# The deviations of the second and third norm in the attention stage: a power on GpSimd instead of a logarithm and an exponential on ScalarE

### What does this kernel compute?

```python
x = x + _layernorm(attention(_layernorm(x)))          # second norm: the one on the attention's output
u = _layernorm(x)
t = u * rsqrt(mean(u * u) + 1e-5) * norm_scale        # third norm: what the router and the experts get
logits = t @ gate_w + gate_b                          # top 2 of 8 experts per token
x = x + _layernorm(u + moe(t))
# _layernorm(x) = (x - mean) / sqrt(var + 1e-5)
# attention: projections, a convolution over time, and for each of 16 heads
#   S = S * exp(g_t) + k_t v_t^T beta_t ;  o_t = q_t S     (a scan over the 512 tokens)
```

### What does the change do?

ScalarE keeps the sums of squares of both norms. For the second norm their scale now goes into the Square. GpSimd computes both deviations: add (or multiply and add) the epsilon, then raise to -0.5. ScalarE's two table loads at L850 and L810 go. In GpSimd's turn the second deviation of batch k-1 comes first, the third one between the second and the third query product.

```diff
@@ -347,6 +347,7 @@
             square = at("square", [P, 2, C, P], BF16)
             ss2 = at("ss2", [P, C])
             rs2, tsc, tb = at("rs2", [P, C]), at("tsc", [P, C]), at("tb", [P, C])
+            var2, var3, minus_half = at("var2", [P, C]), at("var3", [P, C]), at("minus_half", [P, C])
             RT = 4
             tr = at("tr", [P, RT, C, TOP, W])
             tTs = at("tTs", [P, T])
@@ -373,7 +374,7 @@
             s_mask, s_pos, s_slot, s_route = sem("s_mask"), sem("s_pos"), sem("s_slot"), sem("s_route")
             s_copy = [sem(f"s_copy{r}") for r in range(RT)]
             s_sent = [sem(f"s_sent{r}") for r in range(RT)]
-            s_w1 = sem("s_w1")
+            s_w1, s_half = sem("s_w1"), sem("s_half")
             B_C0, B_C1, B_K, B_D, B_N, B_O, B_W, B_T = bank
             FIRST, LAST = -2, NB + 2
             now = slice(K - 1, K - 1 + T)
@@ -756,15 +757,11 @@
 
                     def second_norm(b):
                         act.wait_ge(s_wo, b + 1)
+                        after(act, s_rs2, b)
                         for c in range(C):
                             last = act.activation(square[:, 0, c], B_W[:, c * P:(c + 1) * P], ACT.Square,
-                                                  accum_out=ss2[:, c:c + 1])
+                                                  scale=D ** -0.5, accum_out=ss2[:, c:c + 1])
                         last.then_inc(s_ss2, 1)
-                        act.wait_ge(s_ss2, b + 1)
-                        after(act, s_x1, b)
-                        act.activation(rs2[:], ss2[:], ACT.Ln, scale=1.0 / D, bias=EPS_LN_AT).then_inc(s_l2, 1)
-                        act.wait_ge(s_l2, b + 1)
-                        act.activation(rs2[:], rs2[:], ACT.Exp, scale=-0.5).then_inc(s_rs2, 1)
 
                     def third_norm(b):
                         act.wait_ge(s_x1, b + 1)
@@ -773,12 +770,6 @@
                             last = act.activation(square[:, 1, c], X[:, n, :], ACT.Square, bias=NEGM[:, n:n + 1],
                                                   accum_out=SSQ3[:, n:n + 1])
                         last.then_inc(s_ss3, 1)
-                        act.wait_ge(s_ss3, b + 1)
-                        after(act, s_t, b)
-                        act.activation(tsc[:], SSQ3[:, b * C:(b + 1) * C], ACT.Ln, scale=(1.0 + EPS_RMS) / D,
-                                       bias=EPS_T_AT).then_inc(s_l3, 1)
-                        act.wait_ge(s_l3, b + 1)
-                        act.activation(tsc[:], tsc[:], ACT.Exp, scale=-0.5).then_inc(s_tsc, 1)
 
                     def tokens(b):
                         act.wait_ge(s_tb, b + 1)
@@ -806,8 +797,6 @@
                     for k in range(FIRST, LAST + 1):
                         b1, b2, e = k + 1, k + 2, k - 1
                         if valid(b1):
-                            if valid(e):
-                                act.preload_act_table_set(SILU_SET)
                             keys(b1)
                             queries(b1)
                             key_squares(b1)
@@ -846,8 +835,6 @@
                             act.preload_act_table_set(SILU_SET)
                             values_of(b2)
                         if valid(k):
-                            if valid(b2):
-                                act.preload_act_table_set(LOG_SET)
                             second_norm(k)
                         if valid(b1):
                             query_squares(b1)
@@ -856,9 +843,26 @@
 
                 @blk.gpsimd
                 def _(pool):
+                    pool.memset(minus_half[:], -0.5).then_inc(s_half, 1)
+                    pool.wait_ge(s_half, 1)
+
+                    def second_deviation(b):
+                        pool.wait_ge(s_ss2, b + 1)
+                        after(pool, s_x1, b)
+                        pool.tensor_scalar(var2[:], ss2[:], EPS_LN, None, ALU.add).then_inc(s_l2, 1)
+                        pool.wait_ge(s_l2, b + 1)
+                        pool.tensor_tensor(rs2[:], var2[:], minus_half[:], ALU.pow).then_inc(s_rs2, 1)
+
+                    def third_deviation(b):
+                        pool.wait_ge(s_ss3, b + 1)
+                        after(pool, s_t, b)
+                        pool.tensor_scalar(var3[:], SSQ3[:, b * C:(b + 1) * C], (1.0 + EPS_RMS) / D, EPS_RMS * EPS_LN,
+                                           ALU.mult, ALU.add).then_inc(s_l3, 1)
+                        pool.wait_ge(s_l3, b + 1)
+                        pool.tensor_tensor(tsc[:], var3[:], minus_half[:], ALU.pow).then_inc(s_tsc, 1)
+
                     def shift(b):
                         pool.wait_ge(s_tsc, b + 1)
-                        after(pool, s_t, b)
                         pool.tensor_tensor(tb[:], NEGM[:, b * C:(b + 1) * C], tsc[:], ALU.mult).then_inc(s_tb, 1)
 
                     def query_product(b, v):
@@ -884,10 +888,13 @@
 
                     for k in range(FIRST, LAST + 1):
                         e = k - 1
+                        if valid(e):
+                            second_deviation(e)
                         if valid(k):
                             query_product(k, 0)
                             query_product(k, 1)
                         if valid(e):
+                            third_deviation(e)
                             shift(e)
                         if valid(k):
                             for v in range(2, HD):
```

### What does the profiler show before the change?

How to read it: one execution, slowest core, us unless ns; L and a number is a source line. 1 busy time by engine, 2 the same in 40 slices (tenths; PEclk the granted TensorE clock), 3 DMA queues, 4 the chain that set the end, 5 groups by cost and what they waited for, 6 DMA issues and landing times. The chain is left out here.

```text
span 809.7 us, 13472 instructions
## 1 busy us (share of the span) xinstructions
PE 631.0 (78%) x3532; PEld 407.3 (50%) x3532; DVE 562.2 (69%) x1271; ACT 525.4 (65%) x1317; POOL 471.2 (58%) x489
## 2 busy tenths in 40 slices
PE   2258999989899899999996400599999999963784
PEld 2023444444354444444442300488889888852563
DVE  4338779889878898888897222477778777741665
ACT  3154899989889899889883300365656555642665
POOL 4003345597776977678587572077777676770333
PEclk9988999999999999999995755699999999985999
DMA  7704455444654445565444112123333333307922
GB/s 199 235 0 105 104 117 118 96 98 107 138 137 112 99 100 135 130 144 125 98 109 112 50 49 73 54 81 93 101 92 92 91 89 94 97 24 200 269 77 78
DMA packets 79050, 87.57 MB, mean 108 GB/s; under 512 B 10169, under 2 KB 54876, under 8 KB 78978
## 3 DMA queue, kind: packets, MB, share of 16 engines
q1 hardware_dynamic: 70274, 69.79, 34.8%
q0 software_dynamic: 8704, 16.93, 7.2%
HBM read 25.69 MB, written 24.28 MB: 62 GB/s over the span
## 5 line engine op out<-in xcount | busy, mean ns | idle before, releaser
L867 POOL TENSOR_TENSOR Sv<-Sv,qs 128x512 f32<-128x512 f32 x128 | 158.5, 1270 | 100.8 <-DVE Sv L543 95.2
L1163 POOL DMA_INDIRECT expert_results<-yw,G x144 | 145.9, 1014 | 90.3 <-ACT yw L1145 46.7
L875 POOL DMA_INDIRECT routed_rows<-tr,slot x128 | 123.9, 968 | 61.9 <-issue 35.7
L543 DVE TENSOR_TENSOR_SCAN Sv<-bank,kv 128x512 f32<-128x512 f32 x128 | 146.0, 1201 | 1.5
L449 PE MATMUL bank<-Sv,red 128*128 128x512 f32 x256 | 133.6, 628 | 15.4 <-POOL Sv L867 14.6
L1129 ACT ACTIVATE thi<-bank,ns 128x256 f16<-128x256 f32 x72 | 34.1, 474 | 93.5 <-PE bank L984 93.5
L1020 PE MATMUL bank<-w,hid 128*128 x576 | 87.6, 288 | 0.0
L392 PE MATMUL bank<-xhi,wchi 128*128 128x512 f16 x192 | 75.2, 391 | 7.2 <-ACT vs L680 4.4
L994 PE MATMUL bank<-thi,w1hi 128*128 128x256 f16 x288 | 79.5, 276 | 0.0
L995 PE MATMUL bank<-thi,w1lo 128*128 128x256 f16 x288 | 79.4, 276 | 0.0
L996 PE MATMUL bank<-tlo,w1hi 128*128 128x256 f16 x288 | 79.3, 275 | 0.0
(11 more groups left out here) (207 smaller groups left out, 1320.3 us busy)
## 6 DMA issues: line engine op xcount, KB each, us to landing
kv<-vw SPq DMA_DIRECT2D x128, 256.0 KB, 5.4
G<-routed_rows SPq DMA_DIRECT2D x72, 130.0 KB, 2.1
Y<-expert_results SPq DMA_DIRECT2D x32, 256.0 KB, 5.0
tr<-tr SPq DMA_DIRECT2D x16, 256.0 KB, 2.7
out_dram<-O SPq DMA_DIRECT2D x16, 256.0 KB, 2.3
expert_results<-yw,G POOLq DMA_INDIRECT x144, 2.3
routed_rows<-pad SPq DMA_DIRECT2D x16, 130.0 KB, 3.5
w<-in_L_ffn_mlp_w_dram SPq DMA_DIRECT2D x1, 2048.0 KB, 12.7
```

Of the source, the lines that this page charges most:

```text
L543: dve.tensor_tensor_scan(Sv[:, v], B_D[:], kv[:, v], 0.0, ALU.mult, ALU.add).then_inc(s_scan, 1)
L867: pool.tensor_tensor(Sv[:, v], Sv[:, v], qs[:, b % 2], ALU.mult).then_inc(s_qS, 1)
L875: pool.indirect_dma_start(rows, bass.IndirectOffsetOnAxis(ap=slot[:, g % 2, h * C + c, k:k + 1], axis=0), tr[:, r, c, k, :], None).then_in ...
L1163: pool.indirect_dma_start(results, bass.IndirectOffsetOnAxis(ap=G[:, t % DEPTH, h, P + 1:W].bitcast(I32), axis=0), yw[:, t % RING, h], Non ...
```

### What were the times without the change?

| what | value |
|---|---|
| time, median of 3 runs | 814.03 us (813.15 to 815.73) |
| profiled execution: its own time / its span | 811.63 us / 809.7 us |
| busy over the span: PE, DVE, ACT, POOL | 631.0, 562.2, 525.4, 471.2 us |
| query products (L867), mean of one | 1270 ns |
| scans (L543), mean of one | 1201 ns |
| a table load of ScalarE (L810, L819, L846, L850), mean | 1283 ns |
| the four small activations (L765, L767, L778, L781), means | 297, 205, 297, 205 ns |
| start of the six query products (v = 2 to 7) in turns 3, 5, 7, 9, 11, 13, 15 | 145.58, 194.76, 245.42, 294.37, 342.04, 389.96, 437.63 us |

### What was expected?

The prediction took a loop through GpSimd's queue and VectorE's update to set the attention stage's pace: +22 us for turns with scatters, -6 for the first three, +5 at the end, sum +21; forecast 836 us, range 824 to 850.

### What happened to the run time?

Change in run time: +4.4%.

| | before | after |
|---|---|---|
| time, median | 814.88 us (813.15 to 816.1, 4 runs) | 850.39 us (850.34 to 852.21, 4 runs) |
| ratio, 95% interval | | 1.0443 (1.0417 to 1.0469) |
| profiled execution: time / span | 811.63 / 809.7 us | 852.21 / 850.4 us |
| busy PE, DVE, ACT, POOL | 631.0, 562.2, 525.4, 471.2 us | 644.7, 562.7, 472.2, 512.4 us |

A forecast was written before the change was run, and what follows sets the result against it.

The forecast's parts named there:

- The direction: Whole kernel: the change makes it slower, chance 0.87, against 0.09 for faster and 0.04 for the same.
- the loop: Attention stage: GpSimd's queue, second deviation, update, kv products, scans, query products, scatters again; 53.5 us per pair, later 50.9.
- the gain of the first three turns: First three turns, without scatters: about 2 us gained in each, together -6 us.
- The main cause: GpSimd's order: second deviation behind eight scatters and an expert's weight half; VectorE's update would wait over 4 us.
- ScalarE's freed 3.7 us per turn: ScalarE, attention stage: two table loads and four small activations with their gaps go, about 3.7 us per batch.
- strongest way to the other side: GpSimd's wait is absorbed elsewhere; half of ScalarE's 3.7 us comes through in fifteen turns, about 786 us; faster: chance 0.09.
- the deviation at 0.8 us: GpSimd, ahead of VectorE's update: second deviation about 0.8 us, estimated from small operations, the power in no row.
- allowed 0.4 us a turn: GpSimd's power: up to 0.4 us more per turn if it is slow, on top of the +21 us sum.
- the pairs of turns: First scatter to last turn: 53.5 us per pair, later 50.9, against about 49.6 and 47.7 before; about +22 us.
- The end of the stage: Attention stage's end: the last batch's deviations stand ahead of the next scatters instead of beside them, +5 us.

### Why the prediction had the cause and missed the size

The prediction was 836 us with a range of 824 to 850; measured were 850.39 us. The direction and the loop were right. The sum was too small by 14 us against the median, and by 20 us in the traced pair of executions, from which the terms below are read (40.9 us at the end of the attention stage, where 21 were forecast). One step was wrong in kind, the gain of the first three turns (7 us). The largest term was mis-sized, that of the turns with scatters (12 us). The last 1 us lies ahead of the first turn. A turn is the pipeline's step by one batch; from turn 3 on it has scatters.

**The main cause, as forecast.** The second deviation stands in GpSimd's order behind eight scatters (about 10 us) and, in turns 3 to 8, behind an expert's weights (1.3 us). Behind turn 7 the sums of squares were there at 276.5 us, GpSimd was free at 281.5, and VectorE's update, which stands ahead of six of the next eight scans, waited 5.29 us. That is one of the long ones: between 100 and 440 us these waits come to 33.0 us in 12 turns, from 0.3 to 5.4 us; before there was one, of 0.4 us. That closes a loop: GpSimd's queue, deviation, update, products of kv, scans, query products, and again the queue. Experiments bear it out. With the second deviation alone put back on ScalarE, its two table loads with it, the kernel took 815.39 us, 1.0036 of the kernel before, so 92% of the loss is gone although the third deviation stayed on GpSimd. With the weights' 1.3 us moved from ahead of the second deviation to behind it and nothing else changed, the kernel took 843.27 us, 6 us less than the changed kernel by the ratios.

**The step that failed: a gain of about 2 us in each of the first three turns, -6 us together.** It took ScalarE's freed 3.7 us per turn as partly on the path. These turns came out 1 us longer (from 69.4 to 70.5 us between the starts of the last six query products in turns 0 and 3), as VectorE now waited about 0.3 us for the power in each. The start of turn 0 was 1.0 us later; it was 1.1 us later also with no second deviation in the kernel, so that is not its work, and what it is stays open. ScalarE was nearly full, but it was not what a turn waited for. In the kernel before, the first of the removed loads (260.44 to 261.72 us) ran beside VectorE's product and two scans, and VectorE reached the update with hardly a pause (0.4 us in 14 turns):

```profile
259.88 1.21 DVE L562 TENSOR_TENSOR kv<-kv,bank 128x1024 f32<-128x1024 f32 x1
261.18 2.34 DVE L543 TENSOR_TENSOR_SCAN Sv<-bank,kv 128x512 f32<-128x512 f32 x2
263.48 1.12 DVE L577 SCALAR_TENSOR_TENSOR X<-bank,rs,X 128x128 f32<-128x128 f32 x4
```

The clean test left the second deviation out, kept both loads saved and added nothing to another engine. It took 813.41 us, 1.0004 of the kernel before (0.999 to 1.0018), and 69.2 us for those three turns. The 3.7 us are worth nothing here, with GpSimd's queue in the way or without it. ScalarE's time became waits for VectorE, in one turn 1.70 us for the update and 1.80 us for the products of kv. The prediction's strongest way to the other side, half of that time coming through in fifteen turns (786 us), falls with it.

**A term mis-sized: the deviation at 0.8 us.** It took 1.39 us from the start of its first operation to the update (281.57 to 282.96), of which the power alone is 1.04 us, a term that stood in no row of the kernel before. The power of the second deviation, all 16 of them (ns, minimum/median/maximum):

```profile
L854 POOL TENSOR_TENSOR rs<-var,minus_half x16: 1038/1042/1047, 93.4 to 495.4; 128x4 f32<-128x4 f32 x16
```

That is 0.6 us more in each of twelve turns, 7 us. The prediction named this and allowed 0.4 us a turn for it, outside its sum. With the power replaced by a multiplication the kernel took 837.31 us, 12 us less by the ratios.

**The largest miss, the pairs of turns: +22 us forecast, +34.1 measured.** Forecast were 53.5 us for a pair in turns 3 to 9 and 50.9 later; measured were 55.7 and 53.0 on average ((314.72 - 147.59)/3 and (473.77 - 314.72)/3). Over the six pairs that is 13 us more than the forecast pairs (12 us more than the +22 us in the sum). 7 are the deviation's length. About 1.6 us are turn 7, where the logits came late and the scatters waited 4.85 us for their slots, where turns 3, 5, 9, 11 and 13 show 3.2. 1.7 us are turns 10 and 14, where GpSimd was free before the squares were there and waited 1.03 and 0.70 us. In these three turns TensorE ran at the lower of its clock levels around the start of the six products, and the logits came 7.9 to 8.5 us behind that start, where they came 6.3 us behind it in turns 1 to 6, 9 and 11 to 13, at the higher level; that these 3.3 us are the clock's was not tested alone. The rest, about 2 us, is small gaps that the sum left out.

**The end of the stage.** Forecast were +5 us for the last batch's deviations, which stand ahead of the next scatters; measured were +4.7 us.

**What the loop is worth beyond the wait.** One more reading of the loop was corrected. Moving the deviation among the scatters, so that VectorE waited 0.33 us, still left 843.61 us. The squares of a batch depend on GpSimd's own last query product, 9.6 us earlier, so GpSimd either makes the deviation late, behind its scatters, or stops for the squares among them (1.51 us in turn 7) and is late with the next products. That either way GpSimd is in the loop twice is argued from the order of the operations; one such place was tried. With the second deviation off GpSimd the pairs are back: 49.1 us between turns 7 and 9 with it on ScalarE, 49.3 with it left out, 49.0 before and 56.8 in the changed kernel. Not tried was half the scatters with all else kept.

### What carries over to other kernels?

A small operation moved to another engine costs what stands ahead of it in that engine's program order, and not only its own length (here about a third of the loss): look up in the trace when its input is ready and when the new engine is free, turn by turn, and whether a later operation of the same engine leads back to that input. An engine that is busy nine tenths of a stretch need not set its pace; before crediting freed time, look for the wait of the others on exactly the operations that go earlier, and where there is none, credit nothing. A clean bound takes one run: leave the moved operation out and see whether the rest gains anything.

### What did the runs show of the hardware?

A power of GpSimd on 128x4 elements took 1.01 to 1.04 us, where its product of the same size took 0.20 us and its sum 0.23 us. On ScalarE the logarithm and the exponential of the same values took 0.30 and 0.20 us once the tables were there.

A table load took 1.28 us, and the two removed ones 2.57 us per turn. The Trainium skill ("ScalarE: Activation LUTs", rules for kernel authors) budgets about 2.7 us for every switch of table set; here one switch was one load of 1.28 us, with the next activation 0.02 us behind it (260.44 + 1.28 = 261.72, and 261.74), and the measured one counts.

A sum and product of VectorE on 128x4 elements in SBUF, put ahead of the update in place of the deviation, took 0.14 to 0.17 us in seven turns. In three turns it began inside the first of GpSimd's pair of query products and took 0.34 us, until about that product's end. In one it took 0.71 us, until the first half of an expert's weights was over. In five it began within half a microsecond of the pair's start and took 2.18 to 2.96 us, ending each time with the pair. Leaving this one operation out took the kernel from 831.05 to 813.41 us. The update, with one operand in PSUM, was not held: in the changed kernel it took 1.13 us at 282.96, beside the pair that ran from 282.91 to 285.41. The Trainium skill says that GpSimd shares its SBUF interface with VectorE and contends with VectorE's instructions in a 2-port mode or with two SBUF inputs ("GPSIMD Engine Reference", specifications), and that such an operation in fp32 from SBUF runs at twice the plain rate ("VectorE: DVE Perf Modes", perf-mode tier table). The trace agrees for the small operation, which was held for up to 2.96 us, in five turns until the second of two products and not the first.

In the changed kernel's turns 7, 8, 10 and 14 TensorE's granted clock was at the lower of its levels (1.2 and not 2.4 GHz) around the start of the six query products. In turn 7, in the row for 258 to 260 us (length; busy us and instructions of PE, PE's loads, DVE, ACT, POOL; granted clock; share and GB/s of DMA) it was 0.50 of full speed, behind a stretch in which TensorE had little work, 0.51 us of 2:

```profile
256.00:258.00 2.00, 0.51 (x2) 0.21 (x3) 2.00 (x3) 1.15 (x3) 0.67 (x3) 0.96 0.00 0
258.00:260.00 2.00, 2.00 (x6) 1.05 (x5) 2.00 (x2) 2.00 (x6) 2.00 (x2) 0.50 0.00 0
```

Four of the six projections there took 0.63 us each in place of 0.38, and it is the likely reason for the late logits of that turn; it was not tested alone. Little work in a stretch does not by itself tell when the clock falls: in turn 5 TensorE was busy 0.61 of 2 us (201 to 203 us) and the granted clock stayed at 1.00. In turns 7 and 8 of the kernel before the same projections took 0.38 to 0.39 us.
